# A sandwich layer on eight cores: order and queues of the first loads, matmuls on zeros ahead of the first products, and the order of work at the entry of the FFN

### Which function is being tuned?

```python
def attn(Z, A, r, B, C):                      # Z: (4, 2048, 2048), D = 256
    X, Y = Z[:, :D, :], Z[:, D:, :]
    scores = einsum('bdn,bdm->bnm', B @ X, C @ X)
    att = relu(scores); att[:, 2047, 2047] = 0
    X_out = X + A @ einsum('bdn,bnm->bdm', X, att)
    Y_out = Y + r * einsum('bdn,bnm->bdm', Y, att)
    return concatenate([X_out, Y_out], axis=1)

def ffn(x, gate_w, up_w, down_w, gate_s, up_s, down_s):   # 2048 -> 5632 -> 2048
    hdn = silu((x @ gate_w.T) * gate_s) * ((x @ up_w.T) * up_s)
    return (hdn @ down_w.T) * down_s

x = Z_in
x = x + layernorm(attn(layernorm(x), ...))
x = x + layernorm(ffn(layernorm(x), ...))
```

### Which lines change?

The upper rows come in four loads, two column halves of 1024 for each of two row tiles, where they came in six. The small matrices are loaded by GpSimd's queue, which casts them on the way, once the first of the four loads is in; ScalarE's cast of them goes away. The identities and the constants move from ScalarE's queue to SyncE's, behind the first own tile, which now waits for the third of the four loads. Twelve matmuls on zeros, which write to a bank that nobody reads, stand ahead of the product that gives `gT`, and ten behind it. In the score phases the products with `att` are listed ahead of the side work of the same step, and no longer behind. The differences `T1`, `T2`, `T4` of the last two tiles are computed behind the last tile's normalization, and the down loads 4 and 5 are issued behind weight load 5, no longer at the entry.

```diff
--- before.py
+++ after.py
@@ -215,16 +215,15 @@
 
 
 
-    XCUT = [(0, R), (R, R + MQ), (R + MQ, D)]
+    XCUT = [(0, R), (R, D)]
     xtop_ld = {}
     for k, (lo, hi) in enumerate(XCUT):
         for jt in range(2):
             xtop_ld[(jt, k)] = pg.dma(
                 "sync", f"xt{jt}{k}", xr[:, 2 + jt, lo:hi],
                 t_xtop.ap()[jt * P:(jt + 1) * P, lo:hi])
-    bc_ld = pg.dma("scalar", "bc", stg[:, 0:2, :, :], t_bc.ap()[:, 0:2])
-    idm_ld = pg.dma("scalar", "idm", idm[:, :, :], t_idm.ap())
-    cpk_ld = pg.dma("scalar", "cpk", cpk[:, :], t_cpk.ap())
+    bc_t = pg.dma("gpsimd", "bc", bcb[:, :, :, :], t_bc.ap()[:, 0:2],
+                  [xtop_ld[(0, 0)]])
 
     x_ld, spill, lnf_done, x1_tok = {}, {}, {}, {}
     xslot = [i % 4 for i in range(DT)]
@@ -234,16 +233,27 @@
         x_ld[i] = pg.dma("sync", f"xl{xslot[i]}", xr[:, xslot[i], :],
                          t_x.ap()[dt * P:(dt + 1) * P, :], after)
 
-    load_x(0, [xtop_ld[(0, 2)]])
+    load_x(0, [xtop_ld[(0, 1)]])
+    idm_ld = pg.dma("sync", "idm", idm[:, :, :], t_idm.ap())
+    cpk_ld = pg.dma("sync", "cpk", cpk[:, :], t_cpk.ap())
     load_x(1)
     amx_ld = pg.dma("sync", "amx", stg[:, 2, :, :], t_bc.ap()[:, 2])
 
     eps_t = pg.dv(lambda e: e.memset(eps_c[:, :], EPS))
     pg.ac(lambda e: e.activation(warm[:, :], eps_c[:, :], AF.Ln,
                                  bias=eps_c[:, :]), [eps_t])
-    bc_t = pg.ac(lambda e: e.copy(bcb[:, :, :, :], stg[:, 0:2, :, :]), [bc_ld])
-
-
+
+
+
+    idle_t = pg.dv(lambda e: e.memset(att[:, NT - 1, 0:MQ], 0.0))
+
+    def idle(n, after):
+        for k in range(n):
+            pg.pe(lambda e: e.matmul(
+                ps[:, 3, :], att[:, NT - 1, 0:P], att[:, NT - 1, 0:MQ],
+                start=True, stop=True), after if k == 0 else (), sig=False)
+
+    idle(12, [idle_t, xtop_ld[(0, 0)]])
     g_t = []
     for kt in range(2):
         for it in range(2):
@@ -254,6 +264,7 @@
         g_t.append(pg.ac(lambda e, kt=kt: e.copy(
             gT[:, kt, :], ps[:, LNB[kt], 0:J]), [t]))
         tok_bank[LNB[kt]] = (g_t[-1],)
+    idle(10, [])
 
     for k, (lo, hi) in enumerate(XCUT):
         for jt in range(2):
@@ -455,7 +466,7 @@
         v_epi[(i, q)] = pg.dv(lambda e: e.scalar_tensor_tensor(
             vp[:, i % 2, qs], ps[:, bk, :], sS[:, dt:dt + 1], xr[:, sl, qs],
             ALU.mult, ALU.add, accum_out=nacc[:, dt, q:q + 1]),
-            [t0_tok[(i, q)], s_tok[i], x1_tok.get(i - 2), bc_t, *amx_t])
+            [t0_tok[(i, q)], s_tok[i], x1_tok.get(i - 2), *amx_t])
         tok_bank[bk] = (v_epi[(i, q)],)
 
 
@@ -564,15 +575,21 @@
                        bank16(bk).rearrange("p (k c) -> p k c", c=P), [t])
             tok_bank[bk] = (ev,)
             lnfT_t.setdefault(dt // 4, {})[g] = ev
-        if dt >= 4:
-            for out, in0, in1 in ((T1, B12, B11), (T2, B22, T1), (T4, B21, T2)):
-                bop_t[out] = pg.dv(lambda e, out=out, in0=in0, in1=in1:
-                                   e.tensor_tensor(
-                    bop[:, out, :, o:o + P], bop[:, in0, :, o:o + P],
-                    bop[:, in1, :, o:o + P], ALU.subtract),
-                    [*lnfT_t[0].values(), *lnfT_t[1].values(),
-                     bop_t.get(in1)])
         ltr_t[i] = t
+        if dt >= 4 and i < DT - 2:
+            t_sums(i)
+
+    def t_sums(i):
+
+        dt = ORD[i]
+        o = (dt % 4) * P
+        for out, in0, in1 in ((T1, B12, B11), (T2, B22, T1), (T4, B21, T2)):
+            bop_t[out] = pg.dv(lambda e, out=out, in0=in0, in1=in1:
+                               e.tensor_tensor(
+                bop[:, out, :, o:o + P], bop[:, in0, :, o:o + P],
+                bop[:, in1, :, o:o + P], ALU.subtract),
+                [*lnfT_t[0].values(), *lnfT_t[1].values(),
+                 bop_t.get(in1)])
 
 
     w_ld, dw_ld, w_free = {}, {}, {}
@@ -616,9 +633,6 @@
         done = {t: 0 for t in ts}
         for nt in range(NT):
             score_mm(q, nt)
-            if nt % 2 == 1:
-                for f in side.get(nt // 2, ()):
-                    f()
             for t in ts:
                 i, tq, lo = t
                 if nt >= lo:
@@ -626,6 +640,9 @@
                     for k in range(done[t], upto):
                         t0_mm(i, tq, k)
                     done[t] = upto
+            if nt % 2 == 1:
+                for f in side.get(nt // 2, ()):
+                    f()
 
     v_mm(0, (0, 1))
     c0, c1, c2, c3 = (chunks(i) for i in range(4))
@@ -878,16 +895,18 @@
     g1, u1 = plain_pe(0, 1, 0, 2), plain_pe(1, 1, 0, 3)
     norm_b_dv(last)
     norm_b_ac(last)
+    t_sums(last - 1)
     plain_post(0, 0, 0, 0, g0)
     plain_post(1, 0, 0, 1, u0)
     plain_post(0, 1, 0, 2, g1)
     plain_post(1, 1, 0, 3, u1)
     ltr(last)
+    t_sums(last)
     tmp_free[0] = tmp_free[1] = (ltr_t[6],)
     tmp_free[2] = tmp_free[3] = (ltr_t[7],)
     product(2, 1)
     product(2, 2)
-    for gi in range(DS):
+    for gi in range(4):
         i = 5 + gi // 2
         load_dw(gi, [spill[i], lnf_done[i]])
     for n, (m, gi) in enumerate(((0, 0), (0, 1), (1, 0), (1, 1))):
@@ -930,6 +949,9 @@
             product(m, 3)
             if m + 3 < NM:
                 load_w(m + 3, [w_free[m]])
+            if m == 2:
+                for gi in range(4, DS):
+                    load_dw(gi, [spill[7], lnf_done[7]])
         if b > 0 and n == 3:
             for li in range(BLKS[b - 1]):
                 gi = BASE[b - 1] + li + DS
```

### Where does the old version spend its time?

One profiled execution on the slowest core, in us unless ns is written; L12 is line 12 of the kernel. 1 busy time (PEld: TensorE's weight loads), 2 busy tenths in 40 slices (PEclk: granted clock), 3 DMA queues, 4 the chain that ended last, 5 costly groups with the idle time before them and its releaser, 6 DMA issues.

```text
span 1053.5 us, 12922 instructions; the slowest of 8 cores (1049.5 to 1053.5 us)
## 1 busy us (share of the span) xinstructions
PE 1006.6 (96%) x4868; PEld 461.8 (44%) x4868; DVE 591.6 (56%) x814; ACT 289.5 (27%) x427; POOL 52.1 (5%) x98
## 2 busy tenths in 40 slices
PE   2899999999999999999999999999999999999993
PEld 0345554444444444444444444444444444444441
DVE  3656667445646555654655555654555555555577
ACT  3555666622112012111112112111112121112266
POOL 0000000100001001001001001010010010001010
PEclk9999999999999999999999999999999999999997
DMA  7602331794234625626527329229238247338479
GB/s 210 144 1 110 113 138 50 149 162 81 46 69 79 116 52 87 114 41 104 97 40 123 77 40 147 54 40 159 41 53 147 40 73 128 49 71 162 119 120 200
DMA packets 18636, 101.35 MB, mean 96 GB/s; under 512 B 2192, under 2 KB 2320, under 8 KB 9744
## 3 DMA queue, kind: packets, MB, share of 16 engines
q0 software_dynamic: 13536, 75.50, 42.0%
q1 hardware_dynamic: 4608, 24.38, 6.5%
q10 hardware_dynamic: 432, 0.64, 0.3%
HBM read 152.95 MB, written 16.78 MB: 161 GB/s over the span
## 4 chain that ended last, share of the span: by engine, by line
PE 81%; DMA 5%; DVE 5%; ACT 5%; issue 3%; POOL 0%; DVEq 0%; ACTq 0%; SPq 0%; POOLq 0%
PE ps L799 45%; PE ps L837 28%; PE ps L443 4%; DMA dwb<-dw 3%; PE ps L412 2%; DMA wr<-gu 1%; DVE xr L508 1%; ACT lc L545 1%; DMA xr<-xtop 1%; ACT lc L468 1%; ACT pc L334 1%; PE ps L732 1%; ACT bop L340 1%; DVE acc L826 0%; DVE att L426 0%
## 5 line engine op out<-in xcount | busy, mean ns | idle before, releaser
L799 PE MATMUL ps<-bop,wr 128*128 128x512 bf16 x2352 | 520.0, 379 | 1.7 <-DMA wr<-gu 1.7
L799 PEld LDWEIGHTS ps<-bop,wr 128*128 128x128 bf16 x2352 | 229.9, 98 | 279.3 <-issue 2.5
L837 PE MATMUL ps<-dwb,hdn 128*128 128x512 bf16 x1344 | 307.2, 379 | 1.0 <-DMA dwb<-dw 0.9
L852 DVE TENSOR_TENSOR acc<-acc,ps 128x2048 f32<-128x2048 f32 x70 | 160.2, 2288 | 213.2 <-PE ps L837 213.2
L837 PEld LDWEIGHTS ps<-dwb,hdn 128*128 128x128 bf16 x1344 | 131.3, 98 | 160.5 <-issue 2.9
L772 ACT COPY tmp<-ps 128x512 f32<-128x512 f32 x126 | 73.3, 582 | 347.7 <-PE ps L799 347.7
L780 DVE TENSOR_TENSOR tmp<-tmp,ps 128x512 f32<-128x512 f32 x126 | 86.5, 686 | 92.1 <-ACT tmp L772 46.0
L759 DVE TENSOR_TENSOR wr<-wr 128x1024 bf16<-128x1024 bf16 x168 | 114.2, 686 | 8.2 <-DMA wr<-gu 3.7
L443 PE MATMUL ps<-att,xT 128*128 128x512 bf16 x512 | 117.4, 379 | 0.5 <-DVE xT L341 0.5
L710 ACT ACTIVATE sg<-tmp,cpks 128x512 bf16<-128x512 f32 x63 | 45.5, 722 | 239.7 <-DVE tmp L780 239.7
L443 PEld LDWEIGHTS ps<-att,xT 128*128 128x128 bf16 x512 | 49.5, 98 | 58.2 <-issue 1.0
(11 more groups left out here) (93 smaller groups left out, 390.5 us busy)
## 6 DMA issues: line engine op xcount, KB each, us to landing
wr<-gu POOLq DMA_DIRECT2D x44, 1024.0 KB, 9.7
dwb<-dw POOLq DMA_DIRECT2D x42, 512.0 KB, 18.0
xr<-x SPq DMA_DIRECT2D x8, 1024.0 KB, 6.1
y<-xr SPq DMA_DIRECT2D x8, 1024.0 KB, 3.9
y<-acc POOLq DMA_DIRECT2D x6, 1024.0 KB, 8.8
x1r<-y SPq DMA_DIRECT2D x2, 1024.0 KB, 6.0
xr<-xtop SPq DMA_DIRECT2D x2, 512.0 KB, 9.1
xr<-xtop SPq DMA_DIRECT2D x4, 256.0 KB, 11.5
```

The lines of the kernel that those rows point to most:

```text
L799: t = pg.pe(lambda e, c=c: e.matmul(ps[:, bk, :], wr[:, m % WS, ws, c * P:(c + 1) * P], bop[:, bs, c, :], start=(k in (1, 2, 5) and c == 0 ...
L837: t = pg.pe(lambda e, gi=gi, li=li, hc=hc: e.matmul(ps[:, banks[hc], :], hdn[:, gi % HS, tt * P:(tt + 1) * P], dw_at(gi)[:, hc * MQ:(hc + ...
L852: acc_t[tt] = pg.dv(lambda e: e.tensor_tensor(dst, dst, src, ALU.add), [t, acc_t[tt]])
```

### How long did it take before?

| what | us |
|---|---|
| measured, median of 3 (lowest, highest) | 1055.78 (1053.21, 1227.72) |
| profiled execution, its own time | 1055.02 |
| span of its slowest core (core 7; all cores 1049.5 to 1053.5) | 1053.5 |
| PE busy in the span | 1006.6 (96%) |
| PE busy in 0 to 18 us, 22 to 46, 46 to 80, 200 to 240 | 1.01, 19.80, 32.90, 36.60 |
| PE busy in 980 to 1053.5 us | 57.19 |
| six loads of upper rows, issued from SyncE | 1.06 to 4.93 |
| small matrices: cast on ScalarE, end | 9.69 |
| `gT` written | 11.31 |
| fourth weight load (`load_w(3)`): issue, landing | 219.21, 232.35 |

### Faster or slower?

About level: a run takes 0.38% less time than it did.

| | kernel before | changed kernel |
|---|---|---|
| median of 7 runs, us | 1053.94 | 1049.98 |
| profiled execution, own time | 1055.02 | 1049.65 |
| span of its slowest core | 1053.5 | 1048.1 |
| spans of its cores | 1049.5 to 1053.5 | 1045.5 to 1048.1 |

The ratio is 0.9962, 95% interval 0.9952 to 0.9972: 4.0 us faster, half of the 8 us that I forecast and inside the stated range. The forecast time of 1048 us is nearer to the measured 1050.0 than the gain is, and that is luck: I started from 1055.8 us, where the median of the kernel before turned out at 1053.9. Runs in which one die ran slower are left out of the ratio.

A forecast was written before the change was run, and what follows sets the result against it. PE was taken to bound the kernel, with hardly any idle from 240 to 980 us. Head loads 3, clock 2 and FFN entry 3.3 sum to about 8 us off 1055.8, giving 1048 us, range 1043 to 1053.5.

The forecast's parts named there:

- The new order of loads starts V 3 us earlier: Head: upper rows in by about 10.5 us, statistics done at about 12 instead of 16.2; counted as 3 us.
- the one by which the time could end on the other side: Head: small matrices land at 16 us or later, V starts at 22, 3 us late; time stays at 1056 us.
- Zero products bring the clock up, 2 us: Head: zeros ahead speed V by about 1 us and scores by 1 to 1.8, partly hidden; counted as 2 us.
- The wait behind the differences goes, 1.66 us: FFN entry: differences moved behind the last normalization, so PE's idle 1.66 us goes; part of 3.3 us together.
- The wait for the weight load goes, 1.74 us: FFN entry: without down loads 4 and 5 in its queue, weight load 3 lands in time, saving PE's idle 1.74 us.
- The reordered side work gives a few tenths: Score phases: listing side work behind the products with att may give a few tenths; not in the sum.

### Why the prediction had the direction right and twice the size

**The cause of the 4.0 us.** PE got to its long unbroken stretch sooner in two places: its clock was already up when V and the first scores came (2.0 us from V to the first transposes, mean over the cores), and VectorE's differences no longer stood in the last normalization's way (1.5 of the 1.8 us that this stretch lost on every core). Little of either gets through unless the down loads move too. With down loads 4 and 5 put back at the entry of the FFN, and all else changed, the kernel took 1053.5 us beside 1054.6 before: the weight load that PE needed next landed up to 15.0 us after its issue, PE waited up to 3.6 us on it, and where it had waited 2.8 us or more it lost another 1.6 to 1.9 us behind the wait, where the granted clock stood at 0.50 to 0.58. Moving these loads is what lets the gain through; alone, in the kernel before, the move measured 0.9997 (0.9988 to 1.0006), nothing that can be told from zero.

**"The new order of loads starts V 3 us earlier." This step failed, and it is the largest error.** I had taken it that the upper rows would be in by 10.5 us and the statistics over them done at 12 us, not 16.2, once the small matrices were out of their way. The statistics, with their aggregation, ended 1.0 us earlier (15.46 to 14.43, mean over the cores), and V started 0.3 us later (17.46 to 17.72). Four terms had been missed or mis-sized:
- The 16.2 us were those of one core, the latest of eight; the mean without the aggregation was 14.7 us before and is 13.7 after.
- I blamed the slow transfers between 4.5 and 10.5 us on the small matrices, identities and constants. The changed kernel shows the same dip, 123 and 120 GB/s from 4.5 to 7.5 us, with only upper rows in flight, and other cores of the same execution do not have it (232 to 360 GB/s). What makes the dip stays open.
- The small matrices became the last input. `gT` was written at 10.8 us before and at 14.95 after. ScalarE runs in the order of the program and copies `gT` before it takes the logarithm that Xn needs, so Xn, too, was held, by 0.34 us on average. I had named this way as the one by which the time could end on the other side (small matrices in at 16 us or later, V at 22); it happened in part.
- Ten zero products behind `gT` kept PE busy until 18.6 us on the slowest core, when Xn's first pieces had been ready since about 16.9: 0.9 us of V's start on average. The product behind `gT` was quicker with zeros ahead of it (0.63 us on one core, 1.01 without), so the net cost of the zeros was 0.6 us: without them V started at 17.1 us.

With the small matrices issued at once instead, `gT` was done 2.2 us earlier but the statistics ended 0.7 us later. V started 0.6 us earlier than with the change, for the zeros were over by then, and on six of eight cores their effect was gone too: from V to the first transposes it took 26.7 us. The kernel took 1050.8 us beside 1053.7 before, ratio 0.9970, where the change has 0.9962. In these runs, what one of the head's loads gained another lost. "Issuing engines are not separate DMA queues" in the Trainium skill's page "DMA: Bandwidth & Descriptors" says that transfers started by ScalarE, SyncE and GpSimd run on the same 16 DMA engines and interleave; these runs agree, with the 0.7 us of the statistics as the number beside it.

**"Zero products bring the clock up, 2 us." Right in size.** V's four products fell from 1.86 to 1.03 us on the slowest core, and V to the first transposes from 26.8 to 24.8 us. Without the zeros it was 27.1 us and the kernel took 1051.2 us beside 1054.6 before. What I had not seen is that the zeros and the late small matrices need each other. With the head's loads as before and the zeros kept, the zeros ended 1.2 to 4.7 us before V on seven of eight cores, and on all seven the granted clock was 0.50 from 20 to 22 us, the 1.2 GHz level; over the cores V to the first transposes took 26.55 us, and the kernel took 1052.0 us beside 1054.6 before. The one core whose zeros had ended only 0.5 us before V kept the gain, with 24.96 us. So the first transposes stood at 44.24 us before, at 44.26 with the new loads alone, at 44.41 with the zeros alone, and at 42.52 with both. The Trainium skill's page "TensorE: Matmul & The Clock Gate", in "What's actually happening", has two levels, 1.2 GHz when idle and 2.4 GHz when busy; the trace agrees, 0.43 us against 0.22 from the start of one product of 512 columns to the next. The zeros that hold V up by 0.9 us are also those that keep the clock until V.

**"The wait behind the differences goes, 1.66 us." Right, if a little less than all of it.** First plain product to last left transposes took 16.53 us on every core and takes 14.71. With the differences put back it took 16.18 us, so they account for 1.5 of the 1.8 us; the rest is not explained. That kernel took 1051.2 us beside 1054.6 before, 1.3 more than changed by the ratios.

**"The wait for the weight load goes, 1.74 us." Right in mechanism, mis-sized.** The wait is gone on all cores, but four of eight never had it in the profile that I read, and that execution, 1055.0 us, was itself above its median of 1053.9. On the cores of the kernel before the load landed after 10.4 to 10.9 us (no wait) or 12.0 to 14.1 us (0.6 to 2.7 us of wait), and PE needed it about 11.5 us after the issue (on core 7 from 219.21 to the end of the product stretch at 230.7). A wait that sits on such an edge differs from run to run, so one profile is no price for it: alone it was worth 0.4 us, with an interval that holds zero. In the changed kernel with these two loads left at the entry, they stood 5.7 to 7.8 us ahead of the weight load instead of 8.1 to 9.7, it landed after 11.9 to 15.0 us, every core waited, and the two loads cost 3.3 us. That the shorter gap is the cause fits these numbers and was not tested by itself.

**"The reordered side work gives a few tenths." Not shown.** From the first transposes to the first plain product it takes 144.79 us where it took 144.99. But with the new order of the side work and the old head loads it took 145.10, so the 0.2 us come only together with the new loads, and the order alone was not run.

**Not foreseen:** the stretch behind the first down product grew by 0.34 us on average. It has the same excess on cores without any wait for a down load, with every variant that has the new head loads and not with the old ones (781.03 us on the quickest core against 781.37), so it comes with the new loads; by what mechanism stays open.

The terms by which the 8 us shrank are, then: the loads' 3 us became a loss of 0.3, and the weight load's 1.74 became 0.4; the clock's 2 us and most of the differences' 1.66 came as forecast. The 0.4 has an interval that holds zero.

### What carries over to other kernels?

Before an input is moved behind others, look at what becomes the last one, and at what stands behind it on the engine that reads it: an early copy in the program's order can hold a chain that has nothing to do with it. Zeros that warm PE must reach to the first real product; here those that ended 1.7 us or more before it brought almost nothing, and those that overlapped it cost V 0.9 us. When a wait on a load is about as long as the spread of its landing, compare all cores and more than one execution, and ask what happens to it when the work ahead of it gets shorter. Price the wait with what follows it: the longer ones here cost up to 1.9 us beyond their own length.

### What did the runs show of the hardware that I had not expected?

The granted clock in the records is 1.00 over the first 14 us of the changed kernel although 12 zero products took 4.86 us there, 0.4 us per 512 columns; only behind the first change of level does it show the slow one (0.57 from 14 to 18 us on core 5). At the head the pace of the products is to be read, not the clock column:

```profile
0.00:14.00 14.00, 4.86 (x12) 1.60 (x12) 5.26 (x10) 1.58 (x2) 0.90 (x5) 1.00 0.72 171
14.00:18.00 4.00, 3.89 (x13) 1.63 (x14) 2.93 (x8) 2.95 (x7) 0.00 (x0) 0.57 0.86 265
18.00:20.00 2.00, 1.42 (x7) 0.45 (x5) 0.48 (x1) 1.66 (x3) 0.00 (x0) 1.00 1.00 333
```

A wait in the middle of the kernel can bring the slow level back. With down loads 4 and 5 at the entry of the FFN, PE stood idle for 3.6 us on core 6 and the granted clock of the next 2.4 us was 0.52; that core was at its first down product 5.5 us late. Core 5 waited 2.45 us, its clock stayed at 1.00, and it was 2.6 us late.

And the start of V differs by 2.4 to 2.6 us among the eight cores of one execution (16.3 to 18.95 us before, 16.4 to 18.7 after) with the same program, so one core's head is no measure of a change of the loads.
